# A graph kernel's attention stage: selection made one group earlier, target logits spread by column-tiled matmuls, and gathers of the convolution tied to sums

**Profile.** The page is one execution under the profiler, slowest core; times in us unless marked ns, Lnnn a source line. Parts: engine busy times, 40 slices in busy tenths (PEclk is TensorE's granted clock), DMA queues, the critical chain, the costliest instruction groups (busy, mean ns, idle before and its releaser), DMA issues. The chain is left out here.

```text
span 4835.1 us, 104323 instructions
## 1 busy us (share of the span) xinstructions
PE 4392.3 (91%) x30960; PEld 2684.1 (56%) x30960; DVE 3590.2 (74%) x10563; ACT 1438.5 (30%) x3129; POOL 3311.4 (68%) x3481
## 2 busy tenths in 40 slices
PE   5999999999999999997996898989999898898997
PEld 4333333333333333335995666666667666666675
DVE  8777777777777777774444888888888888888887
ACT  4111111111111111112442444444434344444444
POOL 2777777777777777774324777777777777777772
PEclk8999999999999999998997888888887888888878
DMA  6444444444444444445763444444444444444442
GB/s 246 132 130 130 130 131 130 132 130 130 131 131 131 131 131 130 131 130 192 263 256 115 123 124 123 123 122 120 119 117 115 118 118 119 117 117 119 118 116 54
DMA packets 372837, 649.74 MB, mean 134 GB/s; under 512 B 122996, under 2 KB 242854, under 8 KB 372760
## 3 DMA queue, kind: packets, MB, share of 16 engines
q0 software_dynamic: 168896, 476.85, 35.3%
q1 hardware_dynamic: 203864, 171.98, 11.9%
HBM read 546.87 MB, written 101.68 MB: 134 GB/s over the span
## 5 line engine op out<-in xcount | busy, mean ns | idle before, releaser
L2006 POOL DMA_INDIRECT ord_xg<-xpa_rows,ord_meta x1666 | 1600.4, 961 | 578.0 <-issue 419.0
L883 POOL DMA_INDIRECT sub_xg<-y_rows,sub_meta x1668 | 1597.2, 958 | 523.5 <-issue 443.5
L2074 PE MATMUL ord_a<-ord_xg,ord_sel 128*128 128x264 f32 x3332 | 1182.6, 490 | 68.9 <-DVE ord_xg L2431 68.7
L933 PE MATMUL sub_a<-sub_mids,sub_sel 128*32 128x128 f32 (+1 forms) x13344 | 1008.4, 310 | 108.5 <-DVE sub_mids L1091 107.4
L2074 PEld LDWEIGHTS ord_a<-ord_xg,ord_sel 128*128 128x128 f32 x3332 | 728.9, 241 | 225.9 <-DVE ord_xg L2431 96.9
L1091 DVE TENSOR_TENSOR sub_mids<-sub_w,sub_xg 128x384 f32<-128x384 f32 x1668 | 842.1, 546 | 0.0
L1086 DVE TENSOR_TENSOR sub_mids<-sub_w,sub_xg 128x256 f32<-128x256 f32 x834 | 348.2, 417 | 579.1 <-DMA sub_xg<-y_rows,sub_meta 479.3
L1000 ACT ACTIVATE sub_agg_s<-sub_a 128x256 f32<-128x256 f32 x556 | 213.7, 384 | 1749.9 <-PE sub_a L947 1742.8
L933 PEld LDWEIGHTS sub_a<-sub_mids,sub_sel 128*32 128x32 f32 x13344 | 310.8, 108 | 681.2 <-issue 348.4
L913 PE MATMUL sub_w<-sub_fc,sub_ht 64*128 64x256 f32 x3336 | 588.4, 430 | 0.3 <-issue 0.3
L2431 DVE TENSOR_TENSOR ord_xg<-ord_xg,ord_prob 128x1024 f32<-128x1024 f32 x476 | 510.2, 1072 | 0.0
(11 more groups left out here) (189 smaller groups left out, 4298.8 us busy)
## 6 DMA issues: line engine op xcount, KB each, us to landing
sub_sum_rows<-sub_agg_s SPq DMA_DIRECT2D x139, 256.0 KB
sub_xg<-y_rows,sub_meta POOLq DMA_INDIRECT x1668
ord_xg<-xpa_rows,ord_meta POOLq DMA_INDIRECT x1666
ord_x_rows<-x_rows SPq DMA_DIRECT2D x119, 128.0 KB, 2.3
out_dram<-ord_res SPq DMA_DIRECT2D x119, 128.0 KB
xpa_rows<-mid_proj SPq DMA_DIRECT2D x14, 924.0 KB, 5.7
lin_xt<-in_x_t_dram SPq DMA_DIRECT2D x14, 896.0 KB, 12.4
y_rows<-lin_yb SPq DMA_DIRECT2D x14, 896.0 KB, 11.3
```

Source lines behind the costliest of these rows:

```text
L883: nc.gpsimd.indirect_dma_start(xg[:, b, k], None, y, bass.IndirectOffsetOnAxis(ids[:, b, 0, k:k + 1], 0))\
L933: mm = nc.tensor.matmul(a[ROWS * m:ROWS * (m + 1), 0:w].rearrange("p (q f) -> p q f", f=MUL), sel[:, b, k, m], of, start=(j == 0), stop=False,
L2006: nc.gpsimd.indirect_dma_start(xg[:, b, k], None, xpa, bass.IndirectOffsetOnAxis(ids[:, b, k:k + 1], 0))\
L2074: mm = nc.tensor.matmul(psum_a[b % 2][:, 0:WIDE], sel[:, b, k], xg[:, b, k], start=(k == 0), stop=(k == TILES - 1 and not has(i, b, -1)), ...
```

**Old kernel.**

| | before |
|---|---|
| time, median of 3 runs | 4840.49 us (4839.73 to 4845.06) |
| profiled execution | 4837.1 us, span 4835.1 us |
| PE (TensorE) busy | 4392.3 us, 91% |
| PEld (weight loads) busy | 2684.1 us, 56% |
| DVE (VectorE) busy | 3590.2 us, 74% |
| POOL (GpSimd) busy | 3311.4 us, 68% |
| ACT (ScalarE) busy | 1438.5 us, 30% |
| convolution's gathers, first to last start | 99.5 to 2214.7 us |
| attention's gathers, first to last start | 2580.9 to 4754.7 us |

**Reference program.**

```python
xp = (x @ lin_w).reshape(N, HEADS, HEAD_DIM)          # 8 heads of 32
a_i = jnp.einsum('nhc,hc->nh', xp, att_i)             # logits of targets
a_j = jnp.einsum('nhc,hc->nh', xp, att_j)             # logits of sources
alpha = a_i[dst] + a_j[src]
alpha = jnp.where(alpha >= 0, alpha, NEG_SLOPE * alpha)
amax = jax.ops.segment_max(alpha, dst, num_segments=N)
ex = jnp.exp(alpha - amax[dst])
denom = jax.ops.segment_sum(ex, dst, num_segments=N)
alpha = ex / (denom[dst] + SOFTMAX_EPS)
out = jax.ops.segment_sum(xp[src] * alpha[:, :, None], dst, num_segments=N)
# then layer norm, elu, residual and another layer norm
```

**Patch.** Convolution: a gather waits for sums (`agg_done`) where it waited for products (`mids_done`), and the lead is 10 tiles where it was 8. Attention: `select` is split from `prepare` and runs one group further ahead, at the end of VectorE's turn; the target logits `ai` are now the weights, 32 columns wide, of up to four products of 512 columns, each on its own column tile and so its own 32 partitions of `psum_i`; ScalarE copies the result, four transposes by TensorE turn it back, and VectorE adds it in four instructions where there were two; `hand_on` moves from tile 4 to tile 2 of TensorE's turn.

```diff
--- before.py
+++ after.py
@@ -764,7 +764,7 @@
     PAIRS = SUB_TILES // 2
     HALF_PAIRS = PAIRS // 2
     DEPTH = SUB_TILES
-    LEAD = 8
+    LEAD = 10
     with Phase(nc, "sub") as ph:
         fc1 = ph.sb("fc1", [P, P])
         fc2 = ph.sb("fc2", [P, 4 * MUL])
@@ -879,7 +879,7 @@
                             if k % 2 == 0 and (has(i, b, -1) or k >= LEAD):
 
 
-                                wait_alone(pool, mids_done, SUB_TILES * g + k - LEAD + 2)
+                                wait_alone(pool, agg_done, SUB_TILES * g + k - LEAD + 2)
                             nc.gpsimd.indirect_dma_start(xg[:, b, k], None, y,
                                                          bass.IndirectOffsetOnAxis(ids[:, b, 0, k:k + 1], 0))\
                                 .then_inc(rows_in[b][k // 2], 16)
@@ -1842,7 +1842,9 @@
         meta = ph.sb("meta", [P, TURN, 4 * TILES], I32)
         ids = meta[:, :, 0:2 * TILES]
         near = meta[:, :, 2 * TILES:].rearrange("p b (d k) -> p b d k", d=2)
-        ai = ph.sb("ai", [WINDOW, TURN, HEADS])
+
+        ai = ph.sb("ai", [WINDOW, TURN, ROWS])
+        ai_s = ph.sb("ai_s", [P, 4, P])
 
         xg = ph.sb("xg", [P, TURN, TILES, WIDE])
         agg_s = ph.sb("agg_s", [P, 2, WIDE])
@@ -1902,6 +1904,7 @@
         numbered, stepped, set_up = ph.sem("numbered"), ph.sem("stepped"), ph.sem("set_up")
         rel_done, sel_done, turned = ph.sem("rel_done"), ph.sem("sel_done"), ph.sem("turned")
         turned_copied, ai_done = ph.sem("turned_copied"), ph.sem("ai_done")
+        ai_cleared, ai_spread, ai_copied = ph.sem("ai_cleared"), ph.sem("ai_spread"), ph.sem("ai_copied")
         changes, broke, prepared = ph.sem("changes"), ph.sem("broke"), ph.sem("prepared")
         own_done, ends_done, ends_turned = ph.sem("own_done"), ph.sem("ends_done"), ph.sem("ends_turned")
         started, chained, carries = ph.sem("started"), ph.sem("chained"), ph.sem("carries")
@@ -1922,7 +1925,8 @@
         spread_carries = psum_m[:].rearrange("p q f -> p (q f)")
         ramp = psum_own[:, 0:WINDOW]
         marks = psum_own[:, WINDOW:WINDOW + 2 * HEADS * LINE].rearrange("p (d h k) -> p d h k", d=2, h=HEADS)
-        mine = psum_i[:, 0:TILES * HEADS].rearrange("p (k h) -> p k h", k=TILES)
+
+        mine = psum_i[:].rearrange("p (j q c) -> p q j c", j=4, c=ROWS)[:, :, :, 0:HEADS]
         prob = psum_prob[:, 0:TILES * HEADS].rearrange("p (k h) -> p k h", k=TILES)
 
         def has(i, b, d):
@@ -1943,7 +1947,9 @@
                     sp.dma_start(meta[:, b], io["att_meta"][bass.ds(g, 1)].rearrange("o p k -> (o p) k"))\
                         .then_inc(meta_in[b], 16)
                     at = start_of(g)
-                    sp.dma_start(ai[:, b], att[bass.ds(at, WINDOW), HEADS:2 * HEADS]).then_inc(meta_in[b], 16)
+                    if is_pair(g, 0):
+                        sp.wait_ge(ai_cleared, 1)
+                    sp.dma_start(ai[:, b, 0:HEADS], att[bass.ds(at, WINDOW), HEADS:2 * HEADS]).then_inc(meta_in[b], 16)
 
                 def load_x(g, b, first):
                     if not first:
@@ -2022,18 +2028,26 @@
                         last_mm = nc.tensor.transpose(psum_s[:, k % 4], sel[:, b, k], c["ident"][:])
                     last_mm.then_inc(turned, 1)
 
-                def spread(g, b, i, half, first):
-
-                    pe.wait_ge(turned_copied, QUARTS * g + 2 * half + 2)
-                    if half == 0:
-                        pe.wait_ge(meta_in[b], 32 * (i + 1))
-                        if not first:
-                            pe.wait_ge(raw_done, g)
-                    for k in range(half * HALF, (half + 1) * HALF):
-                        last_mm = nc.tensor.matmul(psum_i[:, k * HEADS:(k + 1) * HEADS], sel_t[:, k], ai[:, b],
+                def spread(g, b, i, first):
+
+
+                    pe.wait_ge(meta_in[b], 32 * (i + 1))
+                    if not first:
+                        pe.wait_ge(raw_done, g)
+                    for q in range(QUARTS):
+                        pe.wait_ge(turned_copied, QUARTS * g + q + 1)
+                        size = min(4, TILES - 4 * q)
+                        last_mm = nc.tensor.matmul(psum_i[ROWS * q:ROWS * (q + 1), 0:size * P], ai[:, b],
+                                                   sel_t[:, 4 * q:4 * q + size].rearrange("r k e -> r (k e)"),
                                                    start=True, stop=True, skip_group_check=True)
-                    if half == 1:
-                        last_mm.then_inc(ai_done, 1)
+                    last_mm.then_inc(ai_spread, 1)
+
+                def turn_back(g):
+
+                    pe.wait_ge(ai_copied, g + 1)
+                    for j in range(4):
+                        last_mm = nc.tensor.transpose(psum_i[:, j * P:(j + 1) * P], ai_s[:, j], c["ident"][:])
+                    last_mm.then_inc(ai_done, 1)
 
                 def turn_ends(g, first):
 
@@ -2084,9 +2098,11 @@
                         for q in range(QUARTS):
                             turn_over(0, 0, q, True)
                         turn_ends(0, True)
-                        spread(0, 0, 0, 0, True)
+
+                        pe.wait_ge(ai_cleared, 2)
+                        spread(0, 0, 0, True)
                         spread_chains(0, 0)
-                        spread(0, 0, 0, 1, True)
+                        turn_back(0)
                     for b in range(TURN):
                         g = TURN * i + b
                         if not has(i, b, 0):
@@ -2094,17 +2110,18 @@
                         more = has(i, b, 1)
                         after, after_i = (b + 1) % TURN, i + (b + 1) // TURN
                         for k in range(TILES):
+                            if k == 2 and has(i, b, -1):
+                                hand_on(g, b, not has(i, b, -2))
                             if k == 2 and more:
                                 turn_ends(g + 1, False)
                             if k in (0, 3, 4, 6) and more:
                                 turn_over(g + 1, after, (0, 3, 4, 6).index(k), False)
-                            if k == 4 and has(i, b, -1):
-                                hand_on(g, b, not has(i, b, -2))
                             if k == 7 and more:
                                 spread_chains(g + 1, after)
                             if k == 8 and more:
-                                spread(g + 1, after, after_i, 0, False)
-                                spread(g + 1, after, after_i, 1, False)
+                                spread(g + 1, after, after_i, False)
+                            if k == 11 and more:
+                                turn_back(g + 1)
                             if is_pair(i, 0) and b == 1 and k == 0:
 
                                 pe.wait_ge(ln_made, 2)
@@ -2135,10 +2152,18 @@
 
                     act.wait_ge(turned, QUARTS * g + q + 1)
                     if q == 0 and not first:
-                        act.wait_ge(ai_done, g)
+                        act.wait_ge(ai_spread, g)
                     size = min(4, TILES - 4 * q)
                     nc.scalar.activation(sel_t[:, 4 * q:4 * q + size], psum_s[:, 0:size], ACT.Copy)\
                         .then_inc(turned_copied, 1)
+
+                def take_spread(g):
+
+                    act.wait_ge(ai_spread, g + 1)
+                    if not is_pair(g, 0):
+                        act.wait_ge(ai_done, g)
+                    nc.scalar.activation(ai_s[:].rearrange("p j e -> p (j e)"), psum_i[:], ACT.Copy)\
+                        .then_inc(ai_copied, 1)
 
                 def exponent(g, b, first):
 
@@ -2181,6 +2206,7 @@
                         take_own(0, 0, 0, True)
                         for q in range(QUARTS):
                             turn_out(0, q, True)
+                        take_spread(0)
                         exponent(0, 0, True)
                     for b in range(TURN):
                         g = TURN * i + b
@@ -2198,6 +2224,9 @@
                             act.wait_ge(drop_done, g)
                             nc.scalar.activation(shrink[:], drop[:], ACT.Exp).then_inc(shrunk, 1)
                             root(2 * g - 1)
+                        if more:
+                            take_spread(g + 1)
+                        if has(i, b, -1):
                             powers(g - 1, (b - 1) % TURN)
                             if has(i, b, -2):
                                 results(g - 2, (b - 2) % TURN, not has(i, b, -4))
@@ -2215,6 +2244,8 @@
 
             @block.vector
             def _(dve):
+                nc.vector.memset(ai[:], 0.0).then_inc(ai_cleared, 1)
+                nc.vector.memset(psum_i[:], 0.0).then_inc(ai_cleared, 1)
                 nc.vector.memset(psum_own[:], NEG).then_inc(set_up, 1)
                 nc.vector.memset(own[:], NEG).then_inc(set_up, 1)
                 nc.vector.memset(hand[:], 0.0).then_inc(set_up, 1)
@@ -2242,22 +2273,28 @@
                         .then_inc(ln_made, 1)
```

(50 more changed lines are left out.)

**Effect.** New time over old: 1.0159, so slower.

| | before | after |
|---|---|---|
| time, median | 4843.07 us (4839.73 to 4852.80, 8 runs) | 4920.92 us (4919.07 to 4922.62, 8 runs) |
| ratio after / before | | 1.0159, 95% interval 1.0148 to 1.0170 |
| profiled span | 4835.1 us | 4914.2 us |
| convolution's gathers, first to last start | 99.5 to 2214.7 us | 99.2 to 2204.5 us |
| attention's gathers, first to last start | 2580.9 to 4754.7 us | 2570.6 to 4829.7 us |

What follows compares the result with a forecast made beforehand. The attention's gathers, 17.65 us a group, were taken as the floor, above VectorE and TensorE's 16.8 us. 94 us gained over 117 groups, 10 us lost to leftover waits, convolution about 0: 4840 - 84 = 4756 us, range 4730 to 4805.

Steps and rivals of the forecast that it cites:

- Gathers as the floor, 17.65 us a group: Attention: GpSimd's gathers, 17.65 us per group of 14 when nothing holds them, limit the gain to about 0.8 us a group.
- The 10 us for leftover waits: Attention: perhaps 10 us of the 94 us gained over 117 groups would be lost to waits that remain.
- The new spread is shorter work for TensorE: Attention: 3.6 us a group of narrow matmuls becomes four wide products, 1.5 to 2.5 us, and four transposes, some 0.6 us each.
- TensorE's time a group falls with its work: Attention: VectorE and TensorE would allow 18.55 - 2.03 + 0.3 = 16.8 us a group, below the gathers' 17.65 us.
- 2.03 us of waits: Attention: VectorE's waits a group expected to vanish, 1.35 us for the hand-on's matmuls and 0.68 us for the spread target logits.
- the 0.3 us of the prediction: Attention: time added on VectorE by two more small additions, about 0.3 us a group.
- The waits of VectorE simply go away: Attention: VectorE's waits for the hand-on, 1.35 us a group, and for the spread logits, 0.68 us, would vanish.
- The convolution: about nothing: Convolution: tying gathers to sums with lead 10 instead of 8 leaves the distance nearly the same, about 0 us.
- the other way that the prediction named: Convolution: sums finish later, holding 834 gather pairs 0.15 us longer, while attention gains little: near 4890 us; slower given 0.06.

**Why the prediction was wrong.**

**Main cause.** The change is slower because its new spread of the target logits leaves TensorE idle for about 4 us in every group, and after that gap the engine works at half clock just where the others wait for it. The stretch from VectorE's first weighing to ScalarE's shrink factor (the factor by which the row carried from group to group is scaled) grew from 6.95 to 8.24 us, and its mean granted clock fell from 0.86 to 0.72. With five useless matmuls of 384 columns put into the gap the clock stayed at 1.00, that stretch took 6.58 us, and the kernel took 4725.1 us where the changed one takes 4920.9 and the one before 4831.5 to 4843.1 us. With the old spread put back and everything else as changed it took 4725.6 us; with the new spread as the attention's only change (and the convolution's new tie), 4918.6 us. So the new spread costs 86 us when it is put into the attention of the kernel before (4833.0 us), and 195 us when the selection ahead and the hand-on's move are there, which without it gain 107 us and lose that gain with it. The 195 us compare two series of runs, between which the kernel before differed by 10 us.

**Gathers as the floor, 17.65 us a group: right.** Both kernels that got rid of the clock's loss or of the gap run at 17.7 us a group, with 238 to 239 gathers in 300 us. Their times, 4725 us, are 31 us below the predicted 4756 us. Part of that is a slip of the sum: 18.55 - 17.65 us is 0.9 us a group and not 0.8, over 117 groups 105 us and not 94. The 10 us for leftover waits weren't lost either, and the convolution ended some 6 us earlier.

**The new spread is shorter work for TensorE: right, and that was the trouble.** The four column-tiled products took 1.06 us a group (44.5 us in 42 groups), less than the 1.5 to 2.5 us that were estimated without a row to go by, and the transposes 0.60 us, in place of 3.6 us of narrow matmuls. The section "Part 3: Packing small matmuls — row/col tiling" of the page "TensorE: Matmul & The Clock Gate" of the Trainium skill says that products on different column tiles run at the same time; this trace agrees, with eight records of a modelled 0.55 us in 1.06 us. VectorE's four additions have records of 0.88 us in all where two had 0.60 us, but they overlap: from the first one's start to the next operation it is 0.67 us in place of 0.56 us, so the 0.3 us of the prediction were about 0.1 us.

**TensorE's time a group falls with its work: this is the step that failed.** The prediction took 2.03 us of waits off 18.55 us and added 0.3 us, and so expected VectorE and TensorE to allow 16.8 us a group; a group took 19.3 us. The sum has no term for the clock, which amounts to leaving it as it stood. But the time that was freed on TensorE came back as its own waiting, 4.7 us a group instead of 1.8 us, and with this wait the clock of what followed was lower. The rows that were at hand before showed half of it: a clock of 0.81 to 0.84 in the attention, when the convolution ran at 1.00.

**The waits of VectorE simply go away: wrong for the hand-on.** With the hand-on alone moved to tile 2 the kernel before became 0.33% slower (95% interval 0.20 to 0.47%), not 1.35 us a group faster. The wait went over to the next things from the same chain, the turned ends (0.5 us a group more) and ScalarE's shrink factor (1.0 us more), which stands behind the last quarter of the selection in ScalarE's order. In the changed kernel the hand-on at tile 2 or at tile 4 gave 4920.9 and 4921.9 us, in two series of runs. Waits that one chain ends one after the other can't be subtracted singly. For the spread logits it was right: with the selection in front of them the wait is gone. With the new spread this made no difference that shows (4920.9 us, and 4923.7 us with the selection back at its old place); the gain came with the narrow spread put back. The selection ahead was not run alone, so the 107 us are of the selection ahead, the hand-on's move and the new tie together; the hand-on's move by itself cost 15 us in the kernel before.

**The convolution: about nothing, right.** Its last gather started at 2204.5 us and not at 2214.7 us; in the five other kernels with the new tie it was 2206.5 to 2208.8 us, and in the other one with the old tie 2210.9 us. A few microseconds, and no loss: the other way that the prediction named for a time above, 0.15 us on each of 834 pairs of gathers, did not occur. (It would come to 125 us, so its 4890 us also need 75 us of gain in the attention.) The kernel did get slower, as that way had it, but by another mechanism and in the other stage.

**Where the half clock falls counts, not how much there is.** The changed kernel spends less of its time at half clock than the one before, 27% against 37% from 3500 to 3800 us, and is slower. Before, much of it lay from the last tiles' sums to the next first weighing (mean clock 0.72 there), where VectorE has work of its own; after, it lies where VectorE waits for TensorE. The kernel with the old spread put back has 28% and is 195 us faster than the changed one. What the clock cost shows in the stretch from the first weighing to the shrink factor: in the kernel before it took 6.13 to 6.17 us in the 23 of 42 groups in which the clock was full all through it and 7.5 to 8.4 us in the others, and in the changed kernel 7.5 to 8.8 us in all 40.

On the clock itself the Trainium skill says, in "HAM oscillation — how this bites in real kernels" of "TensorE: Matmul & The Clock Gate", that a loop in which TensorE waits long enough in every turn pays for the fall of the clock again in every turn. This trace agrees: the granted clock fell from 1.00 to 0.50 near the end of the idle 3.89 us, and there were 41 such falls in the 41 groups between 3000 and 3800 us.

What stays open is why the clock of the kernel before falls as well (below), and how that kernel would do at full clock, which wasn't tried.

**What to carry to other kernels.**

Before making TensorE's part shorter in a loop of several engines, look what it will wait for then: if a gap like the 4 us here opens right ahead of the work that the others wait for, expect that work at half clock, and price it so from rows at either level (here 2.13 us for the first two sums, and 1.16 us for the same two at full clock). A stage's mean granted clock doesn't tell; cut the loop into stretches, from one handing over between engines to the next, and read the clock of each. And when a wait is to be removed, ask what the same chain delivers next, since the wait will move there; a cheap test for the clock is to fill the gap with matmuls that nobody reads.

**What the runs showed of the hardware.**

The clock also fell where TensorE was busy without a break. In the kernel before, 28 narrow matmuls of 8 columns run from 3514.2 to 3518.4 us, and:

```profile
3514.00:3516.00 2.00, 2.00 (x19) 1.97 (x17) 1.90 (x10) 1.17 (x2) 1.66 (x2) 1.00 0.38 95
3516.00:3518.00 2.00, 2.00 (x12) 2.00 (x12) 1.15 (x2) 1.65 (x2) 1.39 (x3) 0.55 0.36 108
3518.00:3520.00 2.00, 2.00 (x6) 1.69 (x7) 1.53 (x6) 1.17 (x4) 0.78 (x1) 0.50 0.46 129
```

TensorE was busy for 2.00 us in each 2 us, and yet 1.00 becomes 0.50. Between 3000 and 3800 us this kernel's clock fell 49 times; 30 times one of these matmuls had run within the 2.2 us before, 9 times the fall lay in or right behind a gap of over 2 us, and 10 times neither was so. With the old spread put back into the changed kernel the three were 34, 5 and 5. Why the clock falls there no run separates. Nor does every gap bring it down: in that last kernel TensorE was idle for 2.80 us in one group and the clock stayed at 1.00, and for 3.35 us in the next, where it fell 0.65 us after the gap.
